# Expert weights split in three pieces by a table, and adds that read their offsets from loaded rows

### Which function is being tuned?

```python
x = x + xattn(layernorm(x), ctx_2048, ...)
xt = layernorm(x).reshape(-1, 512)
routing = softmax(xt @ gate_w.T)                 # 2048 x 32
top_w, top_idx = top_k(routing, 8)
full_w = zeros_like(routing).at[rows, top_idx].set(top_w)
full_w = full_w / full_w.sum(-1, keepdims=True)
g = silu(einsum('th,ehi->eti', xt, w_gate))      # 512 -> 192
u = einsum('th,ehi->eti', xt, w_up)
y = einsum('eti,eih->eth', g * u, w_down)        # 192 -> 512
x = x + einsum('eth,te->th', y, full_w)
```

### What does the change do?

The gate-up block becomes two pieces of 768 columns and the down block a third, in tiles of their own (`gu_*`, `down_*`). A table holds for each tile how many gate-up pieces and down blocks are due by then, packed in one integer with a flag or the expert's number. Each engine loads it in one register, unpacks it by shifts and masks, and counts in registers what it has split. A piece of the next expert is due in the second and in the third tile of an expert, the down block in the fourth; an expert's own pieces are due at the latest in its first (gate-up) and second (down) tile. The raw weights of expert e+2 are fetched after the first tile of expert e; before, those of e+3 after its third.

The adds take their offsets from the loaded rows (`xw`). So a slot of `xw` is loaded again only when its add is done: SyncE waits for that, with x fetched two tiles ahead of `xw`, where VectorE waited and copied before. A slot of x is now free after its transpose.

```diff
-        tile_needs = sb("tile_needs", [1, NTX, 2], I32)
-        next_expert = sb("next_expert", [1, NTX], I32)
-        act_needs = sb("act_needs", [1, NTX, 2], I32)
-        dve_needs = sb("dve_needs", [1, NTX, 3], I32)
+        experts_in = sb("experts_in", [1, NTX], I32)
+        act_due = sb("act_due", [1, NTX], I32)
+        dve_due = sb("dve_due", [1, NTX], I32)
         first_tile = sb("first_tile", [1, NTX], I32)
-        tile_token = sb("tile_token", [P, SLOTS], I32)
-        w_raw = sb("w_raw", [P, 2, WCOLS])
-        w_hi = sb("w_hi", [P, 2, WCOLS], F32R)
-        w_lo = sb("w_lo", [P, 2, WCOLS], F32R)
+        gu_raw = sb("gu_raw", [P, 4, GH])
+        gu_hi = sb("gu_hi", [P, 4, GH], F32R)
+        gu_lo = sb("gu_lo", [P, 4, GH], F32R)
+        down_raw = sb("down_raw", [P, 2, DN])
+        down_hi = sb("down_hi", [P, 2, DN], F32R)
+        down_lo = sb("down_lo", [P, 2, DN], F32R)
...
+        def gu_half(w, h):
+            return w[:].rearrange("p (s a) k -> p s (a k)", s=2)[:, bass.ds(h, 1), :]
+        def read_bits(eng, to, code, shift, mask, hi):
+            eng.reg_alu(to, code, shift, ALU.logical_shift_right)
+            if mask:
+                eng.reg_alu(to, to, mask, ALU.bitwise_and)
+            return eng.snap(to, min_val=0, max_val=hi)
         def load_raw(eng, e, s):
-            eng.dma_start(w_raw[:, s, 0:GU_END].rearrange("p (c i) -> p c i", c=HC),
+            eng.dma_start(gu_half(gu_raw, s).rearrange("p a (c i) -> p (a c) i", c=HC),
                           w_gate_up[bass.ds(e, 1), :, :, :].rearrange("a c p i -> p (a c) i")).then_inc(S["raw_loaded"], 16)
-            eng.dma_start(w_raw[:, s, GU_END:WCOLS].rearrange("p (c h) -> p c h", h=H),
+            eng.dma_start(down_raw[:, bass.ds(s, 1), :].rearrange("p a (c h) -> p (a c) h", h=H),
                           w_down[bass.ds(e, 1), :, :, :].rearrange("a c p h -> p (a c) h")).then_inc(S["raw_loaded"], 16)
...
-            row_reg = sp.alloc_register("x_row")
-            def load_tile(eight, k):
+            row_reg = [sp.alloc_register(f"x_row{i}") for i in range(4)]
+            def rows_at(k):
+                return x_sorted[bass.ds(sp.snap(row_reg[k % 4], min_val=0, max_val=SPARE), P), :]
+            def load_x(eight, k):
                 n, i = divmod(k, SLOTS)
-                sp.reg_load(row_reg, x_row[0:1, bass.ds(SLOTS * eight + k, 1)])
-                row = sp.snap(row_reg, min_val=0, max_val=SPARE)
+                sp.reg_load(row_reg[k % 4], x_row[0:1, bass.ds(SLOTS * eight + k, 1)])
                 if is_before(eight, k, TOPK):
                     sp.wait_ge(last_scattered[TOPK - 1 - k], 16 * (U + (TOPK - 1 - k < LATE)))
                 else:
-                    sp.wait_ge(S["act_ready"], SLOTS * (eight + n - 1) + i + 1)
-                rows = x_sorted[bass.ds(row, P), :]
+                    sp.wait_ge(S["xT_ready"], SLOTS * (eight + n - 1) + i + 1)
+                rows = rows_at(k)
                 for g in range(HC):
                     sp.dma_start(xg[G * g:G * g + G, i, :].rearrange("t (b f) -> t b f", b=HC),
                                  rows[:, g * P:(g + 1) * P].rearrange("(b t) f -> t b f", t=G)).then_inc(xg_loaded[i], 16)
-                sp.dma_start(xw[:, i, :], rows[:, H:RW]).then_inc(xg_loaded[i], 16)
-            for k in range(SLOTS + 2):
-                load_tile(0, k)
+            def load_w(eight, k):
+                if not is_before(eight, k, SLOTS):
+                    sp.wait_ge(added[k % 4], 16 * (quarter(eight, k) - 1))
+                sp.dma_start(xw[:, k, :], rows_at(k)[:, H:RW]).then_inc(xw_loaded[k], 16)
+            for k in range(SLOTS):
+                load_x(0, k)
+                load_w(0, k)
+            for k in range(SLOTS, SLOTS + W_BEHIND):
+                load_x(0, k)
             sp.wait_ge(S["tables_ready"], 1)
             turns = load_turns(sp)
             with sp.Fori(1, NT // SLOTS) as eight:
                 with sp.If(2 * eight < turns):
-                    for k in range(2, 6):
-                        load_tile(eight, k)
+                    for k in range(4):
+                        load_w(eight, k)
+                        load_x(eight, k + W_BEHIND)
...
-                pool.indirect_dma_start(out=out, out_offset=bass.IndirectOffsetOnAxis(ap=tile_token[:, k:k + 1], axis=0),
+                pool.indirect_dma_start(out=out, out_offset=bass.IndirectOffsetOnAxis(ap=xw[:, k, E:E + 1].bitcast(I32), axis=0),
                                         in_=y_sb[:, i, :], in_offset=None, compute_op=ALU.add).then_inc(added[i], 16)
...
-            split_reg = split_registers(act_e, 4)
-            coming_reg = act_e.alloc_register("coming")
-            def load_coming_raw(regs):
-                e, h = split_at(act_e, regs)
-                with act_e.If(e > 1):
-                    with act_e.If(e < E - 2):
-                        wait_apart(act_e, "act_passed", (S["gate_up_ready"], e + 1), (S["down_ready"], e + 1), (S["raw_loaded"], 32 * e + 64))
-                        act_e.reg_alu(coming_reg, regs[1], 2, ALU.add)
-                        load_raw(act_e, act_e.snap(coming_reg, min_val=0, max_val=E - 1), h)
+            due_reg, gu_due_reg, down_due_reg, first_reg = (act_e.alloc_register(n) for n in ("due", "gu_due", "down_due", "is_first"))
+            gu_done_reg, down_done_reg, coming_reg = (act_e.alloc_register(n) for n in ("gu_split", "down_split", "coming"))
+            def read_due(j):
+                act_e.reg_load(due_reg, act_due[0:1, bass.ds(j, 1)])
+            def split_gu_hi(gu_due, level=0):
+                done = act_e.snap(gu_done_reg, min_val=4, max_val=2 * E)
+                with act_e.If(done < gu_due):
+                    wait_apart(act_e, "act_passed", (S["raw_loaded"], 16 * (done & 126) + 32))
+                    piece = act_e.snap(done & 3, min_val=0, max_val=3)
+                    act_e.activation(gu_hi[:, bass.ds(piece, 1), :], gu_raw[:, bass.ds(piece, 1), :], ACT.Copy).then_inc(S["gu_hi_ready"], 1)
+                    act_e.reg_alu(gu_done_reg, gu_done_reg, 1, ALU.add)
+                    if not level:
+                        split_gu_hi(gu_due, 1)
+            def split_down_hi(down_due):
+                done = act_e.snap(down_done_reg, min_val=2, max_val=E)
+                with act_e.If(done < down_due):
+                    wait_apart(act_e, "act_passed", (S["raw_loaded"], 32 * done + 32))
+                    h = act_e.snap(done & 1, min_val=0, max_val=1)
+                    act_e.activation(down_hi[:, bass.ds(h, 1), :], down_raw[:, bass.ds(h, 1), :], ACT.Copy).then_inc(S["down_hi_ready"], 1)
+                    act_e.reg_alu(down_done_reg, down_done_reg, 1, ALU.add)
+            def load_coming_raw(is_first):
+                with act_e.If(is_first > 0):
+                    e = act_e.snap(coming_reg, min_val=4, max_val=E - 1)
+                    wait_apart(act_e, "act_passed", (S["gu_ready"], 2 * e - 2), (S["down_ready"], e - 1), (S["raw_loaded"], 32 * e))
+                    load_raw(act_e, e, act_e.snap(e & 1, min_val=0, max_val=1))
+                    act_e.reg_alu(coming_reg, coming_reg, 1, ALU.add)
...
-                act_e.reg_load([split_reg[k % 4][0], split_reg[k % 4][2]], act_needs[0:1, bass.ds(j, 1), :].rearrange("p a b -> p (a b)"))
+                read_due(j)
...
-                if not is_before(eight, k, RAW_AFTER):
-                    load_coming_raw(split_reg[(k - RAW_AFTER) % 4])
-                if not is_before(eight, k, 1):
-                    e, h = split_at(act_e, split_reg[(k - 1) % 4])
-                    with act_e.If(e > 0):
-                        split_down_hi(e, h)
-                e, h = split_at(act_e, split_reg[k % 4])
-                with act_e.If(e > 0):
-                    split_gate_up_hi(e, h)
+                split_gu_hi(read_bits(act_e, gu_due_reg, due_reg, 7, 0, 2 * E))
+                split_down_hi(read_bits(act_e, down_due_reg, due_reg, 1, 63, E))
+                load_coming_raw(read_bits(act_e, first_reg, due_reg, 0, 1, 1))
+            act_e.reg_mov(gu_done_reg, 4)
+            act_e.reg_mov(down_done_reg, 2)
+            act_e.reg_mov(coming_reg, 4)
...
+            dve.tensor_scalar(gu_due, tile_in, 2.0, 2.0, ALU.min, ALU.add).then_inc(S["due_found"], 1)
+            dve.tensor_scalar(down_due, tile_in, 3.0, None, ALU.is_ge).then_inc(S["due_found"], 1)
...
+            dve.scalar_tensor_tensor(gu_due, owner, 2.0, gu_due, ALU.mult, ALU.add).then_inc(S["due_found"], 1)
+            dve.scalar_tensor_tensor(down_due, tile_in, 1.0, down_due, ALU.is_ge, ALU.add).then_inc(S["due_found"], 1)
...
+            dve.scalar_tensor_tensor(gu_due, gu_due, 64.0, down_due, ALU.mult, ALU.add).then_inc(S["due_found"], 1)
+            dve.wait_ge(S["due_found"], 12)
+            dve.scalar_tensor_tensor(dve_due[:], gu_due, 32.0, expert_of[:], ALU.mult, ALU.add)
```

(173 more changed lines are left out.)

1 line of the change is left out of this document (removed).

### What does the profiler show before the change?

The page is one execution under the profiler, slowest core; times in us unless marked ns, Lnnn a source line. Parts: engine busy times, 40 slices in busy tenths (PEclk is TensorE's granted clock), DMA queues, the critical chain, the costliest instruction groups (busy, mean ns, idle before and its releaser), DMA issues.

```text
span 791.1 us, 21266 instructions
## 1 busy us (share of the span) xinstructions
PE 716.0 (91%) x3648; PEld 581.7 (74%) x3656; DVE 579.3 (73%) x1464; ACT 436.7 (55%) x1021; POOL 365.1 (46%) x294
## 2 busy tenths in 40 slices
PE   7999999987578999999999999999999999999994
PEld 5555555556467788888888788888788888888883
DVE  4588888885657777778677777777867778777782
ACT  1765555551135555665565556556556566555652
POOL 1007777777664344443443444434334443344433
PEclk9999999998599999999999999999999999999998
DMA  8987876677899999999999999999999999999965
GB/s 298 363 292 263 300 283 238 236 288 254 287 266 193 202 235 217 213 220 205 208 209 221 203 203 241 213 233 207 211 192 250 203 223 209 229 209 216 181 100 75
DMA packets 174394, 179.73 MB, mean 227 GB/s; under 512 B 36864, under 2 KB 128768, under 8 KB 174368
## 3 DMA queue, kind: packets, MB, share of 16 engines
q0 software_dynamic: 30976, 73.48, 42.6%
q1 hardware_dynamic: 119248, 68.09, 33.5%
q10 hardware_dynamic: 24144, 37.89, 15.3%
HBM read 92.25 MB, written 87.13 MB: 227 GB/s over the span
## 4 chain that ended last, share of the span: by engine, by line
PE 62%; issue 11%; POOL 8%; ACT 4%; DMA 4%; SPq 3%; DVE 3%; ACTq 1%; DVEq 1%; POOLq 0%
PE bank L1228 12%; PE bank L1229 10%; PE bank L1232 10%; POOL x_sorted L420 8%; PE bank L1205 4%; PE bank L1206 4%; PE bank L1207 4%; PE bank L1209 4%; PE bank L1208 4%; SPq L373 2%; PE bank L1060 2%; DMA x_sorted<-xn_kept,slots 2%; PE bank L1188 2%; PE bank L1189 2%; PE bank L1084 1%
## 5 line engine op out<-in xcount | busy, mean ns | idle before, releaser
L465 POOL DMA_INDIRECT out_dram<-ctx_all,tile_token x144 | 231.5, 1608 | 322.7 <-ACT ctx_all L624 167.6
L1228 PE MATMUL bank<-w_hi,xT_hi 128*128 x576 | 201.9, 351 | 23.1 <-issue 17.5
L1229 PE MATMUL bank<-w_lo,xT_hi 128*128 x576 | 196.2, 341 | 0.0
L420 POOL DMA_INDIRECT x_sorted<-xn_kept,slots x112 | 114.7, 1024 | 90.7 <-issue 88.9
L1228 PEld LDWEIGHTS bank<-w_hi,xT_hi 128*128 128x128 f32 x576 | 109.2, 190 | 53.0 <-issue 49.5
L632 ACT ACTIVATE probT<-bank 128x192 f32<-128x192 f32 x144 | 47.4, 329 | 164.6 <-PE bank L1232 151.4
L1232 PE MATMUL bank<-w_hi,xT_lo 128*128 x576 | 124.4, 337 | 0.0
L611 ACT ACTIVATE xT_hi<-x_all 128x512 fp32r<-128x512 f32 x146 | 91.6, 628 | 48.2 <-DVE x_all L961 47.6
L961 DVE STREAM_TRANSPOSE x_all<-x_all 128x512 f32<-128x512 f32 x146 | 103.9, 711 | 16.9 <-DMA x_all<-x_sorted 12.6
L1229 PEld LDWEIGHTS bank<-w_lo,xT_hi 128*128 128x128 f32 x576 | 109.4, 190 | 2.8
L1232 PEld LDWEIGHTS bank<-w_hi,xT_lo 128*128 128x128 f32 x576 | 103.1, 190 | 0.0
(11 more groups left out here) (198 smaller groups left out, 1114.2 us busy)
## 6 DMA issues: line engine op xcount, KB each, us to landing
x_all<-x_sorted SPq DMA_DIRECT2D x584, 64.0 KB
w_raw<-in_w_gate_up_dram ACTq DMA_DIRECT2D x28, 768.0 KB
w_raw<-in_w_down_dram ACTq DMA_DIRECT2D x28, 512.0 KB
x_sorted<-pad_rows SPq DMA_DIRECT2D x1, 8720.0 KB, 31.7
x_all<-in_x_dram SPq DMA_DIRECT2D x8, 512.0 KB
ctx_all<-in_ctx_dram SPq DMA_DIRECT2D x8, 512.0 KB
out_dram<-x_all SPq DMA_DIRECT2D x8, 512.0 KB, 5.5
w_raw<-in_w_gate_up_dram SPq DMA_DIRECT2D x4, 768.0 KB
```

The lines of the kernel that those rows point to most:

```text
L420: pool.indirect_dma_start(out=x_sorted, out_offset=bass.IndirectOffsetOnAxis(ap=to[:, u, k:k + 1], axis=0), in_=rows[:, u, :], in_offset=N ...
L465: pool.indirect_dma_start(out=out, out_offset=bass.IndirectOffsetOnAxis(ap=tile_token[:, k:k + 1], axis=0), in_=y_sb[:, i, :], in_offset=N ...
L1228: pe.matmul(out_gu, xT_hi[:, s, c * P:(c + 1) * P], gate_up(w_hi, c), start=(c == 0), stop=False)
L1229: pe.matmul(out_gu, xT_hi[:, s, c * P:(c + 1) * P], gate_up(w_lo, c), start=False, stop=False)
```

### How fast was the old version?

| what | before |
|---|---|
| device time, median of three runs | 796.48 us |
| the profiled execution's own time | 792.77 us |
| its span | 791.1 us |
| mean granted TensorE clock | 0.976 |
| busy share of the span: TensorE, VectorE, ScalarE, GpSimd | 91%, 73%, 55%, 46% |
| 400 to 500 us: TensorE, VectorE, ScalarE, GpSimd busy | 95.03, 77.07, 60.02, 43.28 us |
| 400 to 500 us: granted clock, moved | 1.00, 221 GB/s |
| windows from 250 to 700 us: mean busy share of the DMA engines | 0.98 to 1.00 |

### What was predicted before the run?

The prediction took TensorE to set the pace in the expert stage. Of 14.1 us of waits ahead of the first down matmul 8 come back, less about 1 us of register work: 796.5 - 7.5 = 789 us, range 779 to 801.

### Faster or slower?

The edit cost 13.1% of the run time.

The changed kernel took 899.06 us (median of 10 runs, 892.65 to 904.31), the kernel before 794.42 us beside it (10 runs, 790.7 to 797.94). The ratio is 1.1314, with a 95% interval of 1.1269 to 1.1358: 105 us slower, where 7.5 us faster was forecast.

What follows compares the result with a forecast made beforehand.

Steps and rivals of the forecast that it cites:

- the sum: For the whole kernel: 8 us won back, less about 1 us for register work, written as 796.5 - 7.5 = 789 us.
- the new register work: Five or six more register operations on VectorE, two or three on TensorE, charged at less than about 1 us.
- The named way to the other side: In the expert stage, raw weights landing half a microsecond late for 25 experts: about 802 us; chance of slower overall 0.20.
- the later fetch of the raw weights: Fetched about nine microseconds later on busy DMA engines; if late, ScalarE stalls at each expert, about 802 us.
- the order in SyncE: A tile of x fetched only behind an old tile's add, said to slow the kernel likewise; no size of its own.
- The expected gain: In the expert stage, 8 of TensorE's 14.1 us of waits ahead of the first down matmul come back.
- the gaps ahead of the first down matmul: TensorE's waits in the expert stage, 14.1 us in 23 gaps, the only ones the change can win: 8 us expected.
- The gaps ahead of the first gate-up matmul: TensorE's waits once in four tiles, at the loop's branches, 15.8 us in 29 gaps; the change leaves the branches.

### Why was the prediction wrong?

**The main cause.** The change made ScalarE's and VectorE's expert loops so long that each return to the loop's head waits for its code: about 4 us on either engine at each of 18 returns, in which ScalarE stands idle for 77.1 us and VectorE for 67.1. With both loops made short and all else of the change kept, the kernel went from 899.06 to 828.74 us (ratio to the kernel before from 1.1314 to 1.0403), and the packets of the instruction queue (the DMA queue of the kind "instruction" on the page) from 203 to 20. The kernel before, with never executed instructions added until its loops were as long, took 918.07 us in one run where it took 796.59. The second cause is the new row fetch, in which x waits behind an old tile's add; undoing it as well gave 787.12 us (ratio 0.9933). In shares of the ratio: 0.091 for the long loops, about 72 us; 0.047 for the row fetch, about 37 us; and -0.007, about 5 us, is what the rest wins. The shares hold for this order of undoing and don't add up singly: on the kernel before, long loops alone cost 121 us and the row fetch alone 12.

**The step that failed: the sum had no term for code.** The forecast charged the new register work with "about 1 us", its time when executed. It counted executed operations and not the length of the loop body, though the diff adds half as many instructions again: 308 to 452 on ScalarE, 214 to 334 on VectorE in a pass of eight tiles. Part of them, the code that would split a second gate-up piece in the same tile, is never entered with these inputs, since every expert has at least four tiles; on VectorE leaving that part out (278 instructions) was enough to end its gaps. ScalarE at 308 and at 227 and VectorE at 278 had no gaps, ScalarE at 452 and VectorE at 334 had them. The Trainium skill, "Runtime: NRT & Kernel Launch", section "Instruction fetch mechanics", says that an engine's instruction memory is refilled in blocks of 256 instructions, two of which it holds on most engines, and that a taken branch to a block that isn't held waits for a DMA. The gaps at the returns, with their packets, agree. That 452 and 334 stall, though both are under 512, would agree only if those loops need a third block; where the blocks begin was not seen. (The sum itself slips by half a microsecond: 8 less 1 is 7, and 7.5 was taken off.)

**A quarter of it in one place.** The loop is written for more tiles than there are, and its last two passes only jump over their body. In the changed kernel each of these jumps and returns waits too, for 2.2 to 4.1 us: from the end of the last full pass to the end of the loop ScalarE took 18.9 us, where it took 1.8 before, and TensorE stood still for 19.6 us there. So by this estimate some 17 of the 72 us come from passes without work.

**Why mending one engine gave little.** With ScalarE's loop alone short the kernel took 887.13 us, with VectorE's alone 873.14, in one run each: 12 and 26 us back, against 70 for both. The two engines return at nearly the same time (at 545.9 and 542.5 us in one pass), so the stall of one runs beside that of the other. That each feeds the other tile by tile, so that the one stall that is left still stops the chain, fits these times but was not shown apart from them.

**TensorE's clock paid too.** From 500 to 600 us the granted clock fell from 0.98 to 0.91 on average: TensorE stood still for several microseconds and then ran at the lower of its levels, 1.2 GHz. Behind a 6.20 us stall of ScalarE near 546 us the down matmuls took 0.43 us each in the chain of waits, against 0.23 in steady work. TensorE's busy time for the same matmuls was 716.0 us before, 754.7 after and 734.5 with both loops short, so an estimate is that some 20 of the 72 us are this; it was not separated by a run.

**The named way to the other side was half right.** The forecast put the later fetch of the raw weights first, at 802 us, and the order in SyncE second. The raw weights cost next to nothing: with both causes undone the later fetch is still there, and ScalarE waits for them for 6.2 us in 19 times, 0.6 at the longest (5.9 us in 14 before). The order in SyncE was real and mis-sized. A tile's x was issued 17.6 us before its transpose in the kernel before (median over the tiles, from the end of its last fetch's issue) and 7.7 us in the changed kernel with short loops, where fetches in the chain took up to 8.0 us to land. At an expert's first tile the adds wait for all earlier ones, then SyncE waits for the add, and VectorE for x. Alone on the kernel before this order cost 12 us, with the rest of the change 37, though x was issued as late there (7.5 us). Why more is lost with the rest is open; the raw weights' new fetch time in the same tile is a candidate that was not tried.

**The expected gain came, in size, from another place.** The forecast wanted 8 us from the gaps ahead of the first down matmul. With both causes undone 5 us are won (0.9933), and those gaps did not shrink: 21.9 us in 29, where they were 14.1 in 23. The gaps ahead of the first gate-up matmul did, from 15.8 us in 29 to 4.4 us in 10, those that the forecast had put down to branches that stay. TensorE's register load of a tile fell from 540 ns for two registers to 303 ns for one, which stands right behind the branch. That the shorter load is the reason is read from the traces and was not run alone. The two kinds of gaps together fell by only 3.6 us, so the rest of the 5 us is not accounted for; that they come near the forecast's 7.5 is luck.

### What carries over to other kernels?

Count the instructions of a loop's body on each engine before and after a change, jumped-over code included; beside it look at the row of the instruction queue on the page, and at the time from the branch at the loop's end to its first operation. Count passes that only jump over their body as well: they return like the others. When a buffer is freed by a later event than before, work out how far ahead its fetch is still issued and set that against the time that a fetch takes to land, and don't put fetches that could run ahead behind a wait that only another fetch needs.

### What did the runs show of the hardware?

Code that was never executed cost 121 us of 797 in one run, more than the whole change, with 202 packets of the instruction queue against 18. From the branch to the first operation at the loop's head it took 0.3 us on VectorE in the kernel before, and 4.7 us on VectorE and 4.5 us on ScalarE on average where the code was fetched again; the engines stood idle for 3.7 and 4.3 us of that, with the DMA engines busy at 84 to 89% of the time. A register load took 303 ns on TensorE for one register and 540 ns for two; on VectorE 312 ns for one and 1,065 ns for three (medians).
